# A decoder layer on one core: half of the softmax clips moved to ScalarE, the order of all engines' steps rewritten, and the last scatters and tail writes rearranged

## The diff under test

Three things are changed in the first stage and where it meets the second. For tiles 1 and 3 of each group VectorE's clip is gone; ScalarE computes Relu(-z) and then Exp(-1 times that), which is the exponential of the clipped value. For tiles 0 and 2 VectorE clips as before. The fixed lists of all four engines and the order in which the two PSUM banks are used are written anew. Group 13's scatters come one step earlier, group 14's have a step of their own, each group's scatters go first to the first-choice lists and then to the second-choice lists, and the expert loads of the first choices no longer wait for the last four scatters and the tails of the second-choice lists. These tails, written by ScalarE's queue before, are written by SyncE's queue behind its first eight block loads. A one-column Gelu ahead of the expert stage is added on ScalarE. The two lists of ScalarE's and VectorE's steps are cut below, as is TensorE's.

```diff
@@ -62,16 +62,17 @@
-USES = [("pvT3", 7), ("vA", 6), ("aoT", 7), ("xnT", 3), ("vB", 6), ("x2", 7), ("kv0", 4), ("kv1", 4),
-        ("nd0", 4), ("nd1", 4), ("pv0", 6), ("xn2T", 5), ("cT", 4), ("q2T", 5), ("hs", 4), ("kp0", 3),
-        ("xn3T", 7), ("pvT0", 6), ("lg", 7), ("pv1", 6), ("q", 3), ("kp1", 3), ("ranks", 7), ("pvT1", 6),
-        ("k2T", 4), ("pv2", 6), ("pv3", 6), ("pvT2", 6)]
+USES = [("vA", 6), ("aoT", 7), ("xnT", 3), ("vB", 6), ("x2", 7), ("pv0", 6), ("kv0", 4), ("kv1", 4),
+        ("nd0", 4), ("nd1", 4), ("xn2T", 5), ("cT", 4), ("q2T", 5), ("hs", 4), ("pvT0", 6), ("xn3T", 7),
+        ("pv1", 6), ("kp0", 3), ("lg", 7), ("q", 3), ("kp1", 3), ("pvT1", 6), ("pv2", 6), ("pv3", 6),
+        ("k2T", 4), ("pvT2", 6), ("ranks", 7), ("pvT3", 6)]
 LAST = NG + 7
 
 BATCHES = [(0, 2), (2, 5), (5, 8), (8, 11), (11, 13), (13, 15), (15, 16)]
 ENDS = {e - 1: k for k, (s, e) in enumerate(BATCHES)}
 ROWS = 8
-SCATTER = {1: [0], 2: [1], 4: [2], 5: [3], 6: [4], 7: [5], 8: [6], 9: [7], 10: [8], 11: [9], 12: [10, 11], 13: [12], 14: [13], 15: [14, 15]}
+SCATTER = {1: [0], 2: [1], 4: [2], 5: [3], 6: [4], 7: [5], 8: [6], 9: [7], 10: [8], 11: [9], 12: [10, 11], 13: [12], 14: [14], 15: [15]}
+AT_GATES = {14: [13]}
...
+        warm = sb("warm", [P, 1])
...
+        z_negated = sem("z_negated")
...
+        sent_last = sem("sent_last")
...
         def ffn_load(sp):
             sp.wait_ge(tables_ready, 1)
-            sp.wait_ge(tails_in, NREG * 16)
+            sp.wait_ge(tails_in, E * 16)
             for m in range(ROWS):
-                sp.wait_ge(sent[m], NG // ROWS * T * 2 * 16)
+                sp.wait_ge(sent[m], (NG // ROWS * 2 - (m == (NG - 1) % ROWS)) * T * 16)
             sp.wait_ge(cleared, CLEARS * 16)
 
             def body(k, r, u):
                 slot, used, _, j, n = block_at(k, r, u, 0)
+                if isinstance(r, int) and (k, r, u) == (0, 1, 0):
+                    write_tails(sp, range(E, NREG))
+                if isinstance(r, int) and (k, r, u) == (1, 0, 0):
+                    sp.wait_ge(tails_in, NREG * 16)
+                    sp.wait_ge(sent_last, T * 16)
                 at_least(sp, y_sent[slot], used * 16)
...
+            act.activation(warm[:], ones[:, 0:1], ACT.Gelu)
...
                     by_values(g, 2, 0)
                     by_values(g, 2, 1)
                     by_values(g, 3, 0)
+                    by_values(g, 3, 1)
+                g = i - 5
+                if 0 <= g < NG:
+                    weights_T(g, 0, 0)
+                g = i - 4
+                if 0 <= g < NG:
+                    keys2(g)
+                g = i - 6
+                if 0 <= g < NG:
                     output_T(g, 2)
-                    by_values(g, 3, 1)
+                g = i - 7
+                if 0 <= g < NG:
+                    rank_in_tile(g)
                 g = i - 5
                 if 0 <= g < NG:
                     scores(g, 2)
+                g = i - 6
+                if 0 <= g < NG:
+                    output_T(g, 3)
+                g = i - 5
+                if 0 <= g < NG:
+                    weights_T(g, 0, 1)
 
...
@@ -1027,8 +1037,14 @@
             def exponentials(g, b):
                 n = g * T + b
-                act.wait_ge(z_clipped, n + 1)
-                act.activation(z[:, b % 2, :], z[:, b % 2, :], ACT.Exp).then_inc(p_ready, 1)
+                if b % 2:
+                    act.wait_ge(z_ready, n + 1)
+                    act.activation(z[:, 1, :], z[:, 1, :], ACT.Relu, scale=-1.0).then_inc(z_negated, 1)
+                    act.wait_ge(z_negated, n // 2 + 1)
+                    act.activation(z[:, 1, :], z[:, 1, :], ACT.Exp, scale=-1.0).then_inc(p_ready, 1)
+                else:
+                    act.wait_ge(z_clipped, n // 2 + 1)
+                    act.activation(z[:, 0, :], z[:, 0, :], ACT.Exp).then_inc(p_ready, 1)
 
...
             def body(i):
+                g = i - 5
+                if 0 <= g < NG:
+                    keys2(g)
+                g = i - 6
+                if 0 <= g < NG:
+                    exponentials(g, 1)
+                    weights_T(g, 0, 1)
+                    values2_A(g)
+                g = i - 7
+                if 0 <= g < NG:
+                    heads_T(g)
+                g = i - 6
+                if 0 <= g < NG:
+                    weights_T(g, 0, 2)
+                g = i - 3
+                if 0 <= g < NG:
+                    x_T(g)
+                g = i - 6
+                if 0 <= g < NG:
+                    weights_T(g, 1, 0)
+                    values2_B(g)
+                g = i - 5
+                if 0 <= g < NG:
+                    norm2(g)
+                g = i - 6
+                if 0 <= g < NG:
+                    weights_T(g, 1, 1)
+                    products(g, 0)
+                    exponentials(g, 2)
...
-                    x3n_T(g)
+                g = i - 7
+                if 0 <= g < NG:
+                    gate_exp(g)
 
             iterations(body)
-            write_tails(act, range(E, NREG))
             ffn_scalar(act)
             store_out(act)
...
@@ -1287,61 +1304,63 @@
-            def scatter(step):
-                for g in SCATTER.get(step, []):
+            def scatter(groups):
+                for g in groups:
                     k = batch_of(g)
                     pool.wait_ge(gate_steps, k * 3 + 3)
                     pool.wait_ge(xn3_ready, (g + 1) * T)
                     wait_apart(pool, placed, (k + 1) * PLACE)
-                    for b in range(T):
-                        n = (g - BATCHES[k][0]) * T + b
-                        for v in range(2):
+                    for v in range(2):
+                        for b in range(T):
+                            n = (g - BATCHES[k][0]) * T + b
                             pool.indirect_dma_start(
                                 out=expert_rows,
                                 out_offset=bass.IndirectOffsetOnAxis(ap=slot[:, k % 4, v, n:n + 1], axis=0),
                                 in_=row[:, g % ROWS * T + b, :], in_offset=None,
-                                bounds_check=EMPTY - 1, oob_is_err=False).then_inc(sent[g % ROWS], 16)
+                                bounds_check=EMPTY - 1, oob_is_err=False)\
+                                .then_inc(sent_last if (g, v) == (NG - 1, 1) else sent[g % ROWS], 16)
 
...
-                    gates(g)
-                g = i - 4
+                    scatter(SCATTER.get(g, []))
...
+                g = i - 6
+                if 0 <= g < NG:
+                    gates(g)
+                    scatter(AT_GATES.get(g, []))
...
@@ -1606,97 +1625,89 @@
             def body(i):
                 g = i - 6
                 if 0 <= g < NG:
+                    softmax_divide(g, 1)
+                g = i - 5
+                if 0 <= g < NG:
+                    maxima(g, 1)
+                g = i - 7
+                if 0 <= g < NG:
+                    choose(g)
+                g = i - 5
+                if 0 <= g < NG:
                     shifted(g, 1)
+                g = i - 6
+                if 0 <= g < NG:
+                    softmax_divide(g, 2)
                 g = i - 7
                 if 0 <= g < NG:
-                    softmax_divide(g, 2)
-                g = i - 6
-                if 0 <= g < NG:
-                    bounded(g, 1)
-                g = i - 4
-                if 0 <= g < NG:
-                    queries(g)
-                g = i - 7
+                    place(g)
+                g = i - 6
                 if 0 <= g < NG:
                     softmax_divide(g, 3)
-                g = i - 6
+                g = i - 5
                 if 0 <= g < NG:
                     maxima(g, 2)
                 g = i - 4
                 if 0 <= g < NG:
+                    moments2_of(g)
+                g = i - 5
+                if 0 <= g < NG:
+                    shifted(g, 2)
+                g = i - 3
+                if 0 <= g < NG:
                     keys(g)
-                g = i - 5
-                if 0 <= g < NG:
-                    moments2_of(g)
-                g = i - 6
-                if 0 <= g < NG:
-                    shifted(g, 2)
-                g = i - 7
+                g = i - 6
                 if 0 <= g < NG:
                     heads_out(g)
-                g = i - 4
...
+                g = i - 5
+                if 0 <= g < NG:
+                    bounded(g, 2)
...
```

More of the change, by code:

```diff
@@ L780, in body @@
                 if 0 <= g < NG:
-                    weights_T(g, 1, 0)
+                    weights_T(g, 1, 1)
+                    scores(g, 3)
+                    by_values(g, 0, 0)
+                    by_values(g, 0, 1)
                 g = i - 4
@@ L806, in body @@
                 if 0 <= g < NG:
-                    weights_T(g, 1, 2)
+                    weights_T(g, 2, 0)
                 g = i - 4
@@ L818, in body @@
                 if 0 <= g < NG:
[L819 to L822, removed]
```

(140 more changed lines are left out.)

173 lines of the change are left out of this document (12 added, 161 removed).

## What the kernel has to compute

```python
x = x + attn(_layernorm(x))      # elu+1 feature maps, 16 heads of 8
x = x + xattn(_layernorm(x))     # below
x = x + ffn(_layernorm(x))       # below

# cross attention
attn = jnp.einsum('bhqd,bhkd->bhqk', q, k) * scale
attn = jnp.clip(attn, -CLAMP, CLAMP)
attn = jax.nn.softmax(attn, axis=-1)
x = jnp.einsum('bhqk,bhkd->bqhd', attn, v).reshape(B, Nq, Cq)

# experts
top_v, top_i = jax.lax.top_k(probs, K)                      # K = 2
for k in range(K):
    pos = ...cumsum(onehot of eid)...                       # rank of the token in its expert's list
    keep = pos < C
    buf = zeros.at[slot].add(x_flat * keep)                 # slot = eid * C + pos
    h = gelu(einsum('ech,ehf->ecf', expert_in, w1))
    y = einsum('ecf,efh->ech', h, w2)
    out = out + tok * (gate * keep)[:, None]
```

## Baseline

| | before |
|---|---|
| time, median of 3 runs | 938.59 us (934.87 to 941.96) |
| the profiled execution: own time, span | 938.48 us, 936.7 us |
| PE, PEld busy | 786.7 us (84%), 669.3 us (71%) |
| DVE, ACT, POOL busy | 651.4 us (70%), 596.8 us (64%), 574.0 us (61%) |

### Its profile

The page is one execution under the profiler, slowest core; times in us unless marked ns, Lnnn a source line. Parts: engine busy times, 40 slices in busy tenths (PEclk is TensorE's granted clock), DMA queues, the critical chain, the costliest instruction groups (busy, mean ns, idle before and its releaser), DMA issues.

```text
span 936.7 us, 24287 instructions
## 1 busy us (share of the span) xinstructions
PE 786.7 (84%) x6735; PEld 669.3 (71%) x6735; DVE 651.4 (70%) x1838; ACT 596.8 (64%) x1212; POOL 574.0 (61%) x755
## 2 busy tenths in 40 slices
PE   2679998999899989998998885149999999999960
PEld 1456776777677767776776664149999999999960
DVE  1578998988998899889988772315554455555534
ACT  2457886879688977897785762026666666666630
POOL 7364645678658888888887773735455555455540
PEclk9869998999999999999998986569999999999985
DMA  8931110122011111101120012412222223333329
GB/s 211 392 108 16 17 17 1 21 37 40 2 17 40 31 24 26 40 25 28 28 40 24 16 47 103 92 50 72 67 66 65 66 56 99 103 99 98 98 83 316
DMA packets 125882, 65.13 MB, mean 70 GB/s; under 512 B 65627, under 2 KB 119105, under 8 KB 125536
## 3 DMA queue, kind: packets, MB, share of 16 engines
q1 hardware_dynamic: 106800, 41.15, 17.8%
q0 software_dynamic: 8704, 17.00, 5.6%
q10 hardware_dynamic: 10288, 5.89, 2.1%
HBM read 33.29 MB, written 31.75 MB: 69 GB/s over the span
## 4 chain that ended last, share of the span: by engine, by line
PE 54%; DVE 20%; issue 10%; ACT 6%; POOL 6%; DMA 3%; SPq 0%; DVEq 0%; POOLq 0%; ACTq 0%
PE S L411 14%; PE PT L422 13%; PE bank L712 6%; PE bank L584 6%; DVE S L1447 3%; POOL expert_rows L1299 3%; PE S L672 2%; ACT v L1024 2%; PE PT L693 2%; PE bank L590 2%; PE bank L402 2%; PE bank L723 2%; DVE st L1366 2%; DVE z L1468 1%; DVE z L1458 1%
## 5 line engine op out<-in xcount | busy, mean ns | idle before, releaser
L477 POOL DMA_INDIRECT y_rows<-x_hg,xt x144 | 143.2, 995 | 147.7 <-DVE x_hg L436 125.3
L411 PE MATMUL S<-xtT,hs_hn 128*128 128x128 f32 x1152 | 158.3, 281 | 0.4
L1299 POOL DMA_INDIRECT expert_rows<-row,slot x128 | 130.4, 1019 | 45.0 <-issue 42.7
L422 PE MATMUL PT<-xb_xbeta,z 128*128 128x128 f32 x1152 | 152.1, 275 | 0.0
L411 PEld LDWEIGHTS S<-xtT,hs_hn 128*128 128x128 f32 x1152 | 141.1, 193 | 5.9 <-issue 1.6
L422 PEld LDWEIGHTS PT<-xb_xbeta,z 128*128 128x128 f32 x1152 | 140.2, 192 | 0.0
L463 ACT COPY xb_xbeta<-w_s 128x512 f32 x144 | 89.0, 618 | 76.8 <-PE PT L422 62.4
L465 ACT ACTIVATE z<-S 128x512 f32<-128x512 f32 x144 | 86.0, 597 | 59.8 <-PE S L411 59.8
L443 DVE COPY hs_hn<-w_s 128x512 f32 x144 | 61.6, 428 | 83.5 <-PE S L411 44.8
L712 PE MATMUL bank<-w_s,v 128*64 128x128 f32 (+1 forms) x1536 | 102.9, 285 | 6.2 <-DVE ao L1479 6.2
L712 PEld LDWEIGHTS bank<-w_s,v 128*64 128x64 f32 (+1 forms) x1536 | 87.8, 142 | 20.4 <-issue 16.7
(11 more groups left out here) (188 smaller groups left out, 1565.1 us busy)
## 6 DMA issues: line engine op xcount, KB each, us to landing
xt<-expert_rows SPq DMA_DIRECT2D x144, 65.5 KB, 1.8
y_rows<-zeros SPq DMA_DIRECT2D x16, 512.0 KB, 6.5
xs<-x SPq DMA_DIRECT2D x16, 256.0 KB, 3.8
w_s<-w SPq DMA_DIRECT2D x2, 2048.0 KB, 9.0
qT_cT<-y_rows SPq DMA_DIRECT2D x16, 256.0 KB
w_s<-y_rows SPq DMA_DIRECT2D x16, 256.0 KB, 4.4
out<-w_s ACTq DMA_DIRECT2D x16, 256.0 KB, 4.9
y_rows<-x_hg,xt POOLq DMA_INDIRECT x144, 2.3
```

The lines of the kernel that those rows point to most:

```text
L411: ins = pe.matmul(S[:, slot % 4, c * BLK:(c + 1) * BLK], w1_e[:, slot % 2, c * P:(c + 1) * P], xtT[:, slot % 2, :], start=True, stop=True)
L422: ins = pe.matmul(PT[slot % 2][:, 0:P], hT[:, slot % 4, c * BLK:(c + 1) * BLK], w2_e[:, slot % 2, c * P:(c + 1) * P], start=(c == 0), stop ...
L477: pool.indirect_dma_start(out=y_rows[kt], out_offset=bass.IndirectOffsetOnAxis(ap=xt[:, slot, P:P + 1].bitcast(U32), axis=0), in_=ys[:, sl ...
L1299: pool.indirect_dma_start(out=expert_rows, out_offset=bass.IndirectOffsetOnAxis(ap=slot[:, k % 4, v, n:n + 1], axis=0), in_=row[:, g % ROW ...
```

## Forecast, written ahead of the run

VectorE and TensorE were taken to share the group stage's limit, with the expert stage and store unchanged. 938.6 - 13 (passage) - 11 (group loop) = 914.6 us, predicted as 915 us, range 899 to 932.

## Timing with the edit

The kernel now needs 1.2% more time.

| | before | changed |
|---|---|---|
| time, median of 4 runs | 937.67 us (934.87 to 941.96) | 947.35 us (944.18 to 948.89) |
| the profiled execution: own time, span | 938.48 us, 936.7 us | 944.18 us, 942.4 us |
| VectorE, ScalarE busy | 651.4 us, 596.8 us | 637.0 us, 629.8 us |

The changed kernel takes 1.0115 times as long as the kernel before, with a 95% interval of 1.0081 to 1.0149. It is slower, and the forecast was faster.

A forecast was written before the change was run, and what follows sets the result against it.

The forecast's parts named there:

- 11 us won in the group loop: Group stage: 0.7 us won in each group, 11 us over 16 groups.
- 13 us in the passage to the experts: Between group and expert stages: twelve fewer scatters before the first load, loads starting near 605.5 us, 13 us earlier.
- a quarter of the 2.7 us: Group stage: share of the time above the floor taken as won by the rewritten lists, 0.7 us a group.
- a floor of 29.5 us: Group stage: least time of a group, about 29.5 us, the middle of TensorE's busy times in two stretches.
- ScalarE's added 2.5 us: Group stage: two Relus a group at the exponential's 1.23 us, bringing ScalarE to 26 to 29 us.
- VectorE and TensorE together as the limit: Group stage: the two share the limit, VectorE busy 28.4 to 30.4 us and TensorE 28.3 to 30.7.
- the prediction's own two stretches: Group stage before the change: two stretches of about a group's 32.2 us, from which engine busy times were read.
- its strongest rival: Group stage: Relu delays ScalarE's copies, lists idle TensorE; 26 us lost against 13 won, about 952 us; slower over 1% 0.05.
- group 14's scatters run in the wait for the last ranks: Passage to the experts: group 14's eight run there, four of group 15 precede the first load; issued by about 601 us.
- the second tails' issue costs nothing behind eight prefetched blocks: Passage to the experts: the other tails' 8 us of issue fall behind eight blocks of about 2 us each, costing nothing.

## Review

### Why the prediction was wrong

**The main cause.** The prediction said 915 us, from 11 us won in the group loop and 13 us in the passage to the experts; the measured time was 947.35 us against 937.67 us. TensorE's own list already nearly filled the group loop, and the rewritten lists, the largest part of the loss, lengthened the groups: in a normal group they put GpSimd's eight scatters on the chain that sets the group's length, 31.1 us where it was 30.25, and in the groups that end a batch they lengthened VectorE's ranking. The Relu on ScalarE costs time in the old lists as well. With the Relu alone the kernel took 1.0084 times as long as before (943.69 us). With the new lists and passage but all clips on VectorE it took 1.0253 times as long (959.92 us). The whole change takes 1.0115 times as long, so the parts don't add up: within the new lists the Relus were faster than the clips that they replace, at the place where these clips were put back. That the lists are the larger part rests on another pair: where the clips and Relus were left out of both kernels, the new lists with the new passage still took 936.97 us and the old ones 923.49 us.

**The group loop, the step that failed.** The prediction took 11 us off for the group loop: a quarter of the 2.7 us between a mean group of 32.2 us and a floor of 29.5 us, won in each of 16 groups. It gave the new lists a gain and ScalarE's added 2.5 us no price. The runs show a loss in its place: the last group's residual addition came 10.2 us later instead of about 11 us earlier. With that term alone set right the sum gives about 936 us, outside the range; with only the passage's term set right (4.5 us instead of 13) it would have stayed inside, at 923 us.

The 2.7 us were mis-sized too. The prediction divided the time between the first and last maxima by their number, and that mean mixed two kinds of groups. From 232 to 523 us in the kernel before the normal ones took 30.0 to 30.9 us and those in which a batch of tokens is ranked 33.8 to 35.2 us. In two normal ones TensorE's timeline leaves 0.6 and 1.3 us uncovered. So in those groups about 1 us was free, not 2.7. The test of this was to take all four clips, 3.2 us a group, from VectorE and give ScalarE nothing: the whole kernel came to 0.9849 of the time before (923.49 us), and the normal group to 29.5 to 30.1 us. The 11 us were thus not out of reach, since the loop got 14.4 us shorter there, but for twice the relief and with nothing to pay. The change relieves VectorE of half of that and charges ScalarE 2.5 us for it.

**The reading of the busy shares.** The prediction named VectorE and TensorE together as the limit, since both were busy for about 28 to 30 us of such a stretch. VectorE's 27.6 us in a normal group were not the limit. One of the prediction's own two stretches had TensorE busy for 30.69 of 31.40 us. The view that says more is TensorE's waits: in the kernel before they name VectorE for 1.4 us over two normal groups, 1.0 us for the residual addition and 0.4 us for `kvb` (a product to which VectorE adds the bias). Such a view doesn't tell what delayed those steps; that the clips ahead of them matter little is shown by leaving all four out, which shortened the normal groups by 0.2 to 1.1 us.

**The Relu on ScalarE.** The prediction counted it as 2.5 us on an engine with room. In the old lists that was wrong. ScalarE is indeed busy only 28 of 31.5 us with the Relu alone. What counts is what stands behind it: in its list come the copies that empty PSUM banks, and TensorE waited 0.85 us and 0.7 us in each group for two of them. The normal group went from 30.25 to 31.5 us. The Trainium skill, Perfetto Trace Analysis, Optimizing Scalar/DVE Operations, says that if VectorE is saturated, "offloading some work to Scalar (or even GPSIMD) may make sense", and that an engine that isn't saturated may still cause bubbles on others. The trace agrees with the second: here ScalarE had 3.5 us idle in the group and cost TensorE 1.55 us.

**The lists in a normal group.** The prediction named a danger near to this as its strongest rival (waits of TensorE on ScalarE's copies and new idling from the lists, 952 us) and gave slower by over 1% a chance of 0.05. The idling came; in the changed kernel's normal groups it was not for copies of the transposed pieces. The chain of work that ended last is followed back by the profile from each step to what released it. In a normal group of the changed kernel it goes round once in 31.11 us, from one inverse root on GpSimd (`shift`) through the norm, TensorE's matmuls and VectorE's moments to GpSimd's eight scatters, the residual step `x_hg` behind them and the next inverse root. Some of its pieces:

```profile
398.75 0.24 POOL shift L1249
...
423.68 0.97 POOL expert_rows L1316
424.95 0.97 POOL expert_rows L1316
425.94 1.30 POOL x_hg L1270
...
428.61 0.35 DVE st L1385 x2
...
429.86 0.24 POOL shift L1249
```

In the kernel before the same view of a normal group holds no scatter, though the scatters are the same eight. Leaving four of the eight out of the changed kernel tests this: the scatters are off the chain, which then runs through TensorE's list, and the normal group is 30.3 to 30.4 instead of 31.1 us. With clips and Relus left out and all scatters kept the chain still goes through the scatters, in 30.3 us. So with the new lists the chain through GpSimd's scatters holds the normal group, and a second limit, TensorE, stands 0.8 us behind it.

TensorE also waits up to 0.9 us in such a group for `kvm` (the masked key-value product of the linear attention), which VectorE makes behind the clip of tile 2. That clip is the slow one:

```profile
402.46 1.27 POOL L1264 TENSOR_TENSOR xb_xbeta<-xs,vb 128x512 f32<-128x512 f32 x1
402.92 1.47 DVE L1487 TENSOR_SCALAR z<-z 128x1232 f32<-128x1232 f32 x1
403.82 0.67 POOL L1249 TENSOR_SCALAR shift<-mv 128x4 f32<-128x4 f32 x1
404.31 0.41 DVE L1426 TENSOR_TENSOR kvm<-bank,bmask 128x256 f32<-128x256 f32 x1
404.96 0.73 PE L594 MATMUL bank<-kvm,qT_cT 128*128 128x144 f32 x4 [0.88 <-DVE kvm L1428]
```

It took 1.47 us where its median is 0.80 us: it began while GpSimd's addition was running and ended 0.66 us after that. This wait isn't what sets the group's length, as `kvm` doesn't lie on the chain; GpSimd's `shift` beside the clip does, and it took 0.67 instead of 0.24 us. In the kernel with half of the scatters the clip shown overlaps the addition for only 0.15 us and takes 0.80 us, and the wait for `kvm` is 0.3 instead of 1.6 us over two groups:

```profile
401.85 0.80 DVE L1486 TENSOR_SCALAR z<-z 128x1232 f32<-128x1232 f32 x1
402.58 0.41 DVE L1425 TENSOR_TENSOR kvm<-bank,bmask 128x256 f32<-128x256 f32 x1
```

In three other normal groups of that kernel the clip still took 1.46 to 1.47 us, and these groups took 30.45 to 30.52 us, against 30.3 to 30.7 with the fast clip. So there the slow clip cost little.

**The lists where a batch ends.** The four groups from 232 us on that end a batch took 7.5 us more than before, more than the five normal ones together (3.2 us). Where a batch ends, TensorE waits for VectorE's ranking. Below is one such wait in the kernel before and one in the changed kernel, 2.2 and 3.7 us; over the whole loop the view lists five such waits in each kernel, 12.0 and 13.9 us in all. The second view names a ScalarE copy that had long been done; the matmul waits for the ranking by its semaphore, and the last step of that ended 0.85 us ahead of it:

```profile
PE bank L752 <- DVE gap L1543: 2.2, 1, 2.2
```

```profile
PE bank L762 <- ACT k L950: 3.7, 1, 3.7
```

In this wait the last ranking step, `gap` of 128x12, took 1.92 us where it takes 0.16 us as a rule, and ended 0.04 us after a GpSimd addition that had begun 0.60 us later than the step:

```profile
456.43 1.92 DVE L1562 TENSOR_TENSOR gap<-top 128x12 f32<-128x12 f32 x1
457.03 1.28 POOL L1270 TENSOR_TENSOR x_hg<-hs_hn,vb 128x512 f32<-128x512 f32 x1
```

VectorE's ranking steps, the same in number and shape, were busy for 41.4 us in all before and 47.5 us after; in the three kernels with the old lists it was 40.5 to 41.4 us, in the five with the new ones 45.0 to 47.5. So the new order makes VectorE's own steps longer, most of all where a batch ends. How much of the 7.5 us that is, no run separates.

In both kernels TensorE's granted clock over the stretch with the long wait is 0.95 instead of 1.00, so that some matmuls run at the lower of the clock's two levels: in the changed kernel 31.5 us busy against 29.3 to 29.5 us in a normal group. The start-up is part of the lists' price too: the first residual addition came at 107.2 to 110.9 us in the five kernels with the new lists and at 103.6 to 105.4 us in the three with the old ones.

**The passage.** The expected 13 us between the first tail and the first expert load were there (12.8 us). What the prediction left out took 8.3 us of them back. The prediction let group 14's scatters run in the wait for the last ranks and didn't look at group 13's, which now stand ahead of the last group's inverse root and held it for 4.4 us (594.37 - 589.94); on the path from there to the last ranks nothing makes that good, since the time from the last residual addition to the last router scores rose from 9.5 to 13.8 us. With the old places of scatters and tails in the changed kernel it was 9.5 us again. And the prediction said that the second tails' issue costs nothing behind eight prefetched blocks. The queue was through with the first eight loads at 628.65 us and came to the ninth at 638.50, too late: TensorE waited 2.5 us for the ninth block, the eight matmuls behind that wait took 1.50 us instead of 1.06 (granted clock 0.63 from 640.6 to 643.0 us), and the time from the first load to the end of the kernel grew from 317.9 us (936.7 - 618.79) to 321.8 us (942.4 - 620.56). In the four kernels with these tails at their new place that time was 320.4 to 321.8 us, in the four with the old place 317.7 to 318.4. The net is 4.5 us from the last residual addition to the end. The added one-column Gelu plays no part in it: the load of ScalarE's table, 1.28 us, fell into the wait ahead of the first block in both kernels (at 604.58 and 604.99 us).

**What stays open.** No kernel was tried with the new lists and GpSimd's scatters in another order among its steps, nor one whose clip and ranking avoid GpSimd's additions, nor one with each list changed alone, so how the lists' loss divides among the four engines' orders isn't known. Leaving half of the scatters out also changes what the additions meet, so that run doesn't measure the chain through GpSimd by itself. That chain is the new lists' limit only: with the Relu in the old lists the normal group got 1.25 us longer and no scatter lay on the chain.

### What to carry to other kernels

Split a pipelined loop into its kinds of iterations before a mean is compared with a floor, and take the floor from the engine whose timeline has the fewest gaps in the normal kind: what another engine gives up can win little more than those gaps (here about 1 us in a normal group, and 14.4 us over the whole loop even when the clips were free). Then follow the chain round one iteration, before and after: it can turn to an engine that looked idle enough, here GpSimd with 24.9 us busy of 31.1. Work moved to an engine with idle time must be judged by what stands behind it in that engine's order, here the copies that free TensorE's PSUM banks. And where scatters or tails are moved out of one wait, look at what now stands behind them on the same queue: two such places took back 8.3 of 12.8 us.

### What the runs showed of the hardware

A clip of 128x1232 f32 within SBUF on VectorE got longer when a GpSimd addition of 128x512 was already running. Eleven of the changed kernel's 32 clips took 1.46 to 1.47 us instead of 0.80, each begun 0.46 to 0.47 us after such an addition, and GpSimd's next step, 0.24 us as a rule, took 0.66 to 0.67 us beside them; in the one shown above it ended 0.10 us after the clip. In the kernel before, one clip of 64 took 1.57 us. There the clip at seven places began within 0.01 us of GpSimd's power step, and this took 1.68 to 1.69 instead of 1.04 us while the clip kept its 0.79:

```profile
397.28 0.79 DVE L1468 TENSOR_SCALAR z<-z 128x1232 f32<-128x1232 f32 x1
397.28 1.68 POOL L1235 TENSOR_TENSOR rs<-rs,expo 128x4 f32<-128x4 f32 x1
```

The Trainium skill, SBUF — State Buffer, Who interferes with whom, states it as a rule: the two engines share one pair of ports, and "Issue order, not op shape, decides who blocks." The trace agrees for the addition that began first (1.47 us for the clip). Not every meeting cost something: where the power step began about 0.1 us ahead of the clip, at 203.91 and 366.98 us in the kernel before, both took their usual 1.04 and 0.79 us; there the rule isn't borne out. The order of steps thus changes durations as well as waits, by 0.67 us for the clip and by up to 1.76 us for a ranking step of 0.16 us in this kernel.
